# A transformer tower with routed experts: expert tiles of 512 and 256 rows, and a first group that waits for fewer loads

## What was changed

The table now holds 32 tiles of 512 rows and then 7 of 256. An expert's remainder of at most 256 rows becomes a small tile; where more than 32 full tiles are wanted, the surplus ones are cut in two small ones. Every step of a small tile works on two blocks of 128 rows in place of four, with the same weights; the small tiles lie outside the loop. The table takes 30 dependent steps on the VectorE in place of 16. At the start, the first group's transposes wait for x and the identity, and its first products for their own weight; the waits for all weights and constants move to the first uses behind it (`a_r`, `a_gate`, `a_mix`), and so do the biases of the experts. The loads of the attention's weights, and of the small constants, move from ACT's queue to SP's, behind the others there. The last lines of the code below also stand for the same cut to `n` rows in the other operations of a tile.

```diff
+    NF, EH = NB * T * 2 // ET, ET // 2
+    NT = NF + E - 1
...
+        def subtiles(t):
+            return ES if not isinstance(t[0], int) or number(t) < NF else ES // 2
+
+        def rows_of(t):
+            return subtiles(t) * P
+
+        def added(t, d):
+
+
+            j = number(t) + d + 1
+            if not isinstance(t[0], int):
+                return 16 * ES * j
+            return 16 * (ES * min(j, NF) + ES // 2 * max(j - NF, 0))
...
+            for dst, src in chunked(w_tok, a["L0_tok_w"]):
+                sp.dma_start(dst, src).then_inc(S["tok_in"], 16)
             loads = [
-                *chunked(w_tok, a["L0_tok_w"]),
                 *chunked(w_r, a["L0_attn_WrT"]),
...
+            later = [
+                *chunked(w_qkv[:, :, 0, 0:C], a["L1_attn_WqT"]),
+                *chunked(w_qkv[:, :, 1, 0:C], a["L1_attn_WkT"]),
+                *chunked(w_qkv[:, :, :, C:C + C // 2],
+                         a["L1_attn_WvT"].rearrange("p (two c) -> p two c", two=2)),
+            ]
+            bv = row(a["L1_attn_bv"]).to_broadcast([P, C])
+            later += [(b_raw[:, 0:C // 2], bv[:, 0:C // 2]),
+                      (b_raw[:, C // 2:C // 2 + C], row(a["L1_attn_bk"]).to_broadcast([P, C])),
+                      (b_raw[:, C // 2 + C:2 * C], bv[:, C // 2:C])]
+            for dst, src in later:
+                sp.dma_start(dst, src).then_inc(S["weights_in"], 16)
+            gaps = []
+            for n, name in enumerate(("L1_attn_gq", "L1_attn_gk")):
+                heads_in = a[name].rearrange("(c j d) -> j d c", j=HJ, d=HD)
+                gaps += [(gam[32 * j:32 * j + HD, n, :], heads_in[j]) for j in range(HJ)]
+            sp.wait_ge(S["gaps_zeroed"], 1)
+            for dst, src in gaps:
+                sp.dma_start(dst, src, allow_slow_non_contiguous=True).then_inc(S["weights_in"], 16)
+            sp.dma_start(b1_rows, a["L1_ffn_b1"].rearrange("e (m p) -> (e m) p", p=P)).then_inc(S["b1_in"], 16)
+            assert len(loads) + len(later) + len(gaps) == SP_LOADS, (len(loads), len(later), len(gaps))
...
+                sp.dma_start(ex[u][:, 0:subtiles(t), :],
+                             rows_in[bass.ds(at, rows_of(t)), :].rearrange("(p s) c -> p s c", s=subtiles(t)))\
                     .then_inc(e_rows_in[u], 16)
...
+                if isinstance(g, int) and g == 0:
+                    pe.wait_ge(S["ident_ready"], 1)
...
+                    pe.wait_ge(S["tok_in"], 16 * KC)
...
+            def expert_biases():
+                pe.wait_ge(S["b1_in"], 16)
+                nc.tensor.transpose(ps[0:P, 7, 0:E * FM], b1_rows,
+                                    ident[0:E * FM, 0:E * FM]).then_inc(S["b1_psum"], 1)
...
             def a_r(g):
+                if isinstance(g, int) and g == 0:
+                    pe.wait_ge(S["weights_in"], 16 * N_LOADS)
+                    pe.wait_ge(S["pool_consts"], 1)
+                    pe.wait_ge(S["dve_consts"], 1)
+                    pe.wait_ge(S["b1_ready"], 1)
...
-                for s in range(ES):
+                for s in range(subtiles(t)):
...
+                    x0, x1, x_rest = (x_hl[b][:, 0, 0:n_rows], x_hl[b][:, 1, 0:n_rows], x_lo[b][:, 0:n_rows])
+                    terms = [(w1_hi[b][:, 0, f], x0), (w1_hi[b][:, 1, f], x1), (w1_hi[b][:, 0, f], x_rest),
+                             (w1_lo[b][:, 0, f], x0), (w1_lo[b][:, 1, f], x1)]
                     for n, (w, x) in enumerate(terms):
-                        last = nc.tensor.matmul(ps[:, m % 4, :], w, x, start=(n == 0), stop=(n == len(terms) - 1))
+                        last = nc.tensor.matmul(ps[:, m % 4, 0:n_rows], w, x, start=(n == 0), stop=(n == len(terms) - 1))
...
             def a_gate(g):
+                if isinstance(g, int) and g == 0:
+                    expert_biases()
+                    act.wait_ge(S["weights_in"], 16 * N_LOADS)
+                    act.wait_ge(S["dve_consts"], 1)
...
-                *chunked(w_qkv[:, :, 0, 0:C], a["L1_attn_WqT"]),
-                *chunked(w_qkv[:, :, 1, 0:C], a["L1_attn_WkT"]),
-                *chunked(w_qkv[:, :, :, C:C + C // 2],
-                         a["L1_attn_WvT"].rearrange("p (two c) -> p two c", two=2)),
...
-            act.wait_ge(S["gaps_zeroed"], 1)
-            gaps = []
...
-            act.wait_ge(S["weights_in"], 16 * N_LOADS)
-            act.wait_ge(S["dve_consts"], 1)
-            act.dma_start(b1_rows, a["L1_ffn_b1"].rearrange("e (m p) -> (e m) p", p=P)).then_inc(S["b1_in"], 16)
-            act.wait_ge(S["b1_psum"], 1)
-            nc.scalar.activation(b1_cols, ps[0:P, 7, 0:E * FM], ACT.Copy).then_inc(S["b1_ready"], 1)
-            act.wait_ge(S["b1_ready"], 1)
-            act.dma_start(b1_columns.rearrange("(e p) m -> p e m", p=P),
-                          b1_cols.rearrange("p (e m) -> p e m", m=FM)).then_inc(S["b1_stored"], 16)
-            act.wait_ge(S["b1_stored"], 16)
...
+            init.link(nc.gpsimd.memset(ident[:, :], 0.0))
+            init.link(nc.gpsimd.affine_select(out=ident[:, :], in_=ident[:, :], compare_op=ALU.not_equal, fill=1.0,
+                                              base=0, pattern=[[-1, P]], channel_multiplier=1))
+            pool.sem_inc(S["ident_ready"], 1)
...
-            pool.wait_ge(S["weights_in"], 16 * N_LOADS)
-            pool.wait_ge(S["dve_consts"], 1)
...
                 if at_least(t, 1):
-                    pool.wait_ge(S["e_added"], 16 * ES * j)
+                    pool.wait_ge(S["e_added"], added(t, -1))
                 stand_alone(pool)
-                for s in range(ES):
+                for s in range(subtiles(t)):
...
+            def constants():
+                dve.wait_ge(S["weights_in"], 16 * N_LOADS)
+                dve.wait_ge(S["pool_consts"], 1)
+                for k in range(KC):
...
+                if isinstance(g, int) and g == 0:
+                    zeros()
...
+                if isinstance(g, int) and g == 0:
+                    constants()
...
+            link(nc.vector.tensor_scalar(n_less[:, :], n_tok[:, :], float(-EH), None, ALU.add))
+            nc.vector.tensor_tensor(over[:, :, :], per(n_tok[:, :], 0, [P, E, MAXT]), mth[:, :, :], ALU.is_gt)
+            link(nc.vector.tensor_tensor(over_half[:, :, :], per(n_less[:, :], 0, [P, E, MAXT]), mth[:, :, :],
+                                         ALU.is_gt))
+            nc.vector.tensor_reduce(units[:, 0:E], over_half[:, :, :], AX.X, ALU.add)
+            link(nc.vector.tensor_reduce(n_tiles[:, :], over[:, :, :], AX.X, ALU.add))
+            link(nc.vector.tensor_tensor(units[:, E:2 * E], n_tiles[:, :], units[:, 0:E], ALU.subtract))
+            link(nc.vector.tensor_tensor_scan(unit_end[:, :], one_row[:, :], units[:, :], 0.0, ALU.mult, ALU.add))
...
+            link(nc.vector.tensor_scalar(extra[:, :], unit_end[:, E - 1:E], float(-NF), 0.0, ALU.add, ALU.max))
+            link(nc.vector.tensor_scalar(extra2[:, :], extra[:, :], 2.0, None, ALU.mult))
+            late = slice(NF, NT)
+            link(nc.vector.tensor_tensor(is_split[:, :], nth_half[:, :], extra2[:, :].to_broadcast([P, E - 1]),
+                                         ALU.is_lt))
...
-                    nc.vector.tensor_tensor(h_lo[b][:, m, :], h_full[:, m, :], h_hi[b][:, m, :].bitcast(F32),
+                    nc.vector.tensor_tensor(h_lo[b][:, m, 0:n], h_full[:, m, 0:n], h_hi[b][:, m, 0:n].bitcast(F32),
                                             ALU.subtract).then_inc(S["e_hid_low"], 1)
...
+                    ey[b][:, 0:n, :], ps[:, 4:4 + n, 0:C],
+                    eb2[u][:, :].rearrange("p (o c) -> p o c", o=1).to_broadcast([P, n, C]), ALU.add))
+                exp_chain.link(nc.vector.tensor_tensor(ey[b][:, 0:n, :], ps[:, 4:4 + n, C:2 * C], ey[b][:, 0:n, :],
                                                        ALU.add))
                 exp_chain.end()
-                nc.vector.tensor_tensor(ey[b][:, :, :], ey[b][:, :, :],
-                                        eweight[u][:, :].rearrange("p (s o) -> p s o", o=1)
-                                        .to_broadcast([P, ES, C]), ALU.mult).then_inc(S["e_y"], 1)
+                nc.vector.tensor_tensor(ey[b][:, 0:n, :], ey[b][:, 0:n, :],
+                                        eweight[u][:, 0:n].rearrange("p (s o) -> p s o", o=1)
+                                        .to_broadcast([P, n, C]), ALU.mult).then_inc(S["e_y"], 1)
```

More of the change, by code:

```diff
@@ L218, in build_tower @@
         mth = buf[0][:, 0:E * MAXT].rearrange("p (e m) -> p e m", m=MAXT)
-        jth_i = sg("jth_i", [P, NT, E], I32)
-        jth = buf[1][:, 0:NT * E].rearrange("p (n e) -> p n e", e=E)
+        tile_i = sg("tile_i", [P, NT], I32)
+        pair_i = sg("pair_i", [P, E // 2, 2], I32)
+        odd_i = sg("odd_i", [P, E // 2, 2], I32)
+        over = buf[1][:, 0:E * MAXT].rearrange("p (e m) -> p e m", m=MAXT)
+        over_half = buf[2][:, 0:E * MAXT].rearrange("p (e m) -> p e m", m=MAXT)
+        n_less = sg("n_less", [P, E])
+        units = sg("units", [P, 2 * E])
```

(153 more changed lines are left out.)

67 lines of the change are left out of this document (18 added, 49 removed).

## The program it belongs to

```python
# x: 64 sequences of 256 frames, 192 channels; C = 192, E = 8 experts, F = 768
h = tok(x)                                   # pairs of frames, weighted by a softmax over the pair: 64 x 128 rows
h = h + rwkv(layernorm(h))                   # r, k, v products, a scan over time, output product
h = h + w_out @ gelu(w_in @ layernorm(h) + b)
h = h + attention(layernorm(h))              # 12 heads, layernorm of q and k
flat = layernorm(h).reshape(-1, C)           # 8192 rows
top_w, top_i = top_k(softmax(flat @ router_w.T), 2)
top_w = top_w / top_w.sum(-1, keepdims=True)
for e in range(E):
    w_e = sum(top_w * (top_i == e), axis=-1)[:, None]
    out = out + w_e * (gelu(flat @ w1[e] + b1[e]) @ w2[e] + b2[e])
h = h + out
```

## Where the time went without the edit

| | before |
|---|---|
| median of 3 runs (lowest to highest) | 1908.88 us (1908.26 to 1910.49) |
| the profiled execution: own time, span | 1922.8 us, 1921.0 us |
| busy over the span: PE, DVE, ACT, POOL | 86%, 77%, 64%, 40% |
| first matmul; last weights in, as the DVE's first use of them shows | 24.88 us; 18.48 us |
| last write of the table; first load of an expert's weights | 1303.31 us; 1311.56 us |
| first matmul of the expert stage | 1321.57 us |
| 1400 to 1577 us: PE, DVE, ACT, POOL busy; share of the DMA engines | 176.52, 160.76, 114.36, 130.65 us of 177; 0.71, 166 GB/s |
| load of x: from issue to landing, median | 4.5 us |

### One profiled run, no edit

One profiled execution on the slowest core, in us unless ns is written; L12 is line 12 of the kernel. 1 busy time (PEld: TensorE's weight loads), 2 busy tenths in 40 slices (PEclk: granted clock), 3 DMA queues, 4 the chain that ended last, 5 costly groups with the idle time before them and its releaser, 6 DMA issues.

```text
span 1921.0 us, 33537 instructions
## 1 busy us (share of the span) xinstructions
PE 1647.4 (86%) x10733; PEld 1250.7 (65%) x10733; DVE 1475.9 (77%) x2760; ACT 1220.4 (64%) x3205; POOL 770.9 (40%) x755
## 2 busy tenths in 40 slices
PE   1477989989999899999999877763999999999996
PEld 1243665666656666566566565542999999999885
DVE  3777788888888888888888743324998888899994
ACT  1134777778777776876787756543656665666661
POOL 0001023232341342332333222113577777777775
PEclk9689999999999999999999978656999999999998
DMA  4000011011110110110110000254677766766660
GB/s 111 24 18 11 23 37 44 33 45 35 39 47 25 39 47 25 39 47 33 37 41 26 23 32 21 70 164 137 169 166 161 182 156 151 181 159 153 162 150 1
DMA packets 123810, 147.19 MB, mean 77 GB/s; under 512 B 23025, under 2 KB 102370, under 8 KB 123746
## 3 DMA queue, kind: packets, MB, share of 16 engines
q1 hardware_dynamic: 90240, 114.08, 19.5%
q0 software_dynamic: 28608, 29.93, 8.4%
q10 hardware_dynamic: 4898, 2.37, 0.5%
HBM read 94.63 MB, written 48.14 MB: 74 GB/s over the span
## 4 chain that ended last, share of the span: by engine, by line
PE 68%; DVE 14%; ACT 7%; issue 6%; POOL 2%; another core or an unknown queue 1%; DMA 1%; ACTq 0%; SPq 0%; DVEq 0%; POOLq 0%
PE ps L820 12%; PE ps L833 9%; PE ps L595 7%; PE ps L496 5%; PE ps L670 5%; PE ps L835 4%; PE ps L582 3%; PE ps L483 3%; PE ps L500 3%; PE ps L699 2%; PE ps L686 2%; PE ps L628 2%; PE ps L616 2%; PE ps L587 2%; PE ps L801 2%
## 5 line engine op out<-in xcount | busy, mean ns | idle before, releaser
L1218 POOL DMA_INDIRECT out<-ey,etoken x156 | 277.4, 1778 | 156.8 <-DMA out<-ey,etoken 58.1
L959 ACT ACTIVATE probs<-ps,nmax 128x128 f32<-128x128 f32 x768 | 270.3, 386 | 48.7 <-DVE nmax L1433 45.9
L833 PE MATMUL ps<-w_hl,h_hi 128*128 128x384 f32 x936 | 274.3, 364 | 3.9 <-DVE ey L1669 3.8
L1097 ACT ACTIVATE h_full<-ps,eb 128x512 f32<-128x512 f32 x234 | 167.5, 716 | 161.5 <-PE ps L820 161.4
L835 PE MATMUL ps<-w_hl,h_lo 128*128 128x192 f32 x936 | 235.5, 252 | 0.0
L1433 DVE TENSOR_REDUCE nmax<-ps 128x6 f32<-128x768 f32 x128 | 121.4, 949 | 119.1 <-PE ps L670 86.3
L833 PEld LDWEIGHTS ps<-w_hl,h_hi 128*128 128x128 f32 x936 | 177.3, 189 | 5.4 <-issue 5.4
L835 PEld LDWEIGHTS ps<-w_hl,h_lo 128*128 128x128 f32 x936 | 180.4, 193 | 0.0
L959 ACT ACTIVATION_READ_ACCUMULATOR probs<-ps,nmax 128x1 f32 x768 | 174.4, 227 | 0.0
L1208 POOL TENSOR_TENSOR w_lo<-w_raw,w_hi 128x1536 fp32r<-128x1536 f32 x39 | 157.5, 4037 | 36.0 <-ACT w_hi L1078 36.0
L1098 ACT ACTIVATE h_hi<-ps,eb 128x512 fp32r<-128x512 f32 x234 | 168.7, 721 | 0.0
(11 more groups left out here) (249 smaller groups left out, 3878.5 us busy)
## 6 DMA issues: line engine op xcount, KB each, us to landing
w_raw<-in_L_ffn_w SPq DMA_DIRECT2D x39, 576.0 KB, 4.7
ex<-expert_rows_in SPq DMA_DIRECT2D x39, 528.0 KB, 5.4
w_raw<-in_L_ffn_w SPq DMA_DIRECT2D x39, 384.0 KB
w_raw<-in_L_ffn_w SPq DMA_DIRECT2D x78, 192.0 KB
xt<-in_x SPq DMA_DIRECT2D x16, 768.0 KB, 4.5
expert_rows_in<-xt SPq DMA_DIRECT2D x17, 528.0 KB
hA_kept<-hA SPq DMA_DIRECT2D x16, 384.0 KB
out<-resC SPq DMA_DIRECT2D x16, 384.0 KB, 2.6
```

Source lines behind the costliest of these rows:

```text
L833: nc.tensor.matmul(ps[:, 4 + s, 0:2 * C], h_hi[b][:, m, q], w2_hl[b][:, m, :], start=(m == 0), stop=False)
L959: last = nc.scalar.activation(probs[:, t % 2, HJ * c + j, :], ps[:, 4 + j, c * P:(c + 1) * P], ACT.Exp, bias=nmax[:, t, j, c:c + 1], accum ...
L1097: nc.scalar.activation(h_full[:, m, :], ps[:, m % 4, :], ACT.Gelu, bias=eb1[u][:, m:m + 1])
L1218: nc.gpsimd.indirect_dma_start(total, bass.IndirectOffsetOnAxis(ap=etoken[u][:, s:s + 1], axis=0), ey[b][:, s, :], None, bounds_check=NB * ...
```

## Measured

The kernel now needs 2.5% less time.

| | before | changed |
|---|---|---|
| median (lowest to highest) | 1908.57 us (1908.1 to 1910.49) | 1861.72 us (1859.11 to 1864.09) |
| ratio, 95% interval | | 0.9746 (0.9734 to 0.9758) |
| span of the profiled execution | 1921.0 us | 1859.1 us |

46.9 us less, 2.5%; 1853 us were forecast, in a range of 1838 to 1868. The two spans differ by 61.9 us, more than the times: the profiled execution of before ran 14 us above its median, with 19.7 us of waits of VectorE in the last rounds of the tower that have no releaser in the trace. For the start, the traces of the experiments are therefore used beside it.

A forecast was written before the change was run, and what follows sets the result against it. The prediction took the start's chain of waits and PE in the full tiles as bounds, with VectorE partly held by GpSimd's split in half tiles. Gains: 17 + 35 + 3 = 55 us, giving 1853 us, range 1838 to 1868.

The forecast's parts named there:

- The start: From the first difference of x to the first mixing: mixing starts near 30 us instead of 46.84, 17 us gained, all on the path.
- A tile of 512 rows: Expert stage before the change: one full tile takes 14.52 us, with PE never idle in it.
- A small tile: Expert stage, half tile: 9.5 us, so 7 times 5 us, 35 us gained; weights are still loaded and split for every tile.
- Weight loads as the bound: Small tiles: late weight loads bind them; without loads a tile falls from about 11 to about 9 us, 1846 to 1851 us.
- TensorE's share: PE's part of a half tile in the expert stage: some 7.5 us, not expected to be reached as the tile's time.
- The drain behind the last tile: End of the kernel: loses a half of its product and two of its four scatters, 3 us gained.
- The longer table of tiles: Building the table of tiles: grows by about 5 us inside a slack of 8.
- Slower, a small tile above 17.5 us: Seven small tiles, weight loads and GpSimd's split in unbuffered sequence: 21 us lost, about 1915 us; chance of slower 0.02.

## Review

### Why the prediction was right in sum and wrong in one term

The main cause of the measured 46.9 us: the earlier start of the first group gives 17 us, and the seven tiles of 256 rows give about 30 us (17.1 and 31.2 us, each part measured alone). The second part stays behind the forecast because GpSimd's split of a weight, 4.1 us in every tile, holds VectorE for 3.7 us in a small tile: without the split the kernel took 13 us less.

- **The start, forecast 17 us: the size holds, partly by luck, as its parts do not.** The prediction put x in SBUF at 8 us and took 22 us for the way from the first difference to the mixing, one store of bias columns (2 us) shorter than before. The trace has x at 6.22 us and the way at 19.9 us, since the biases' transposition also stood before the first transposes: these began 2.74 us behind the first difference, and now 1.02 us. So the mixing came 20.7 us earlier (46.84 to 26.13 us). The forecast took the gain at the mixing for the gain at the end. With the changed start alone the kernel took 1893.57 against 1910.69 us, 17.1 us less, and by the traces the last group's router products came 16.9 us earlier. The rest was given back in the first rounds: with the changed start alone the shift was 19.0 us at the first mixing, and 16.7 us at the third group's scan and again at the fifteenth's. One place is seen in the changed kernel: a wait added before the first Gelu kept ScalarE's table load (1.28 us) behind the first product, and TensorE then waited 2.20 us and not 0.86. With that wait moved these 1.3 us came back there, but the kernel's time of 1859.94 us could not be told from 1861.72; where the rest goes stays open.
- **A tile of 512 rows, 14.52 us on TensorE: right.** The full tiles run unchanged in the changed kernel (1732.45 to 1746.97 us, 14.52).
- **A small tile, forecast 9.5 us, is the step that failed: it takes 11.5 us.** The prediction named the right mechanism, work per tile that does not shrink and VectorE standing still beside GpSimd's split, but it mis-sized the term: it charged the mean time of one instruction of before, the last product, 2.83 us, which is 0.56 us plain in a small tile and so 2.3 us of hold. In the full tiles of before the hold cost nothing: with it VectorE was busy 160.8 us of 177 in which TensorE was busy 176.5. It was also larger there than that one instruction shows, some 2.8 us a tile: 1.9 on the last product (2.83 against 0.96 us), 0.6 and 0.4 on two operations of 4 elements (739 and 524 ns in the mean, 160 and 170 where no split ran). In a small tile VectorE's own work is 36 us in five steps, 7.2 us each (measured with the split and the loads taken away), and the hold adds 3.7 us each: 54.3 us busy in 57.5; with 0.6 us idle this is the 11.5. Without the split the kernel took 1848.55 us, 13 us less than the changed one (ratios 0.9680 and 0.9746). Not all of the 13 us need be VectorE's own time: TensorE's granted clock also rose, from 0.85 to 1.00 in these steps, and how much came that way was not separated. A higher clock alone gave nothing: without the loads it was 0.94, and the five steps took the same 57.4 us.
- **Weight loads as the bound: not the first one.** With no loads for the small tiles the kernel took 1864.52 us beside 1910.69, no gain (0.9761). They come second: without the split a small tile took 9.1 us and ScalarE waited for weights; with neither loads nor split it took 1842.20 us, another 6.4 us less, a small tile then took 7.9 us, and TensorE was busy 97%. The forecast of some 7.5 us for TensorE's share was close.
- **The drain behind the last tile, forecast 3 us: about 6.** From the first sum of the last tile to the end before took 14.5 us (1906.53 to 1921.0), now 8.7 us (1850.44 to 1859.1).
- **The longer table of tiles, forecast 5 us in a slack of 8: it held, closely.** From the last group's first scatter to the table's last write it takes 9.9 us instead of 4.0. The first load of an expert's weights is issued behind the scatters as before, now 2.6 us after the table's last write (1279.45, 1282.02) and 8.3 us before.
- **Slower, a small tile above 17.5 us: did not come.** The weights are buffered twice, and the longest step between the first products of two small tiles is 15.1 us (1760.9 to 1776.0, with a full tile's second products in it; else 14.4). The 1915 us named for this case do not follow from its own terms: 21 us lost and 17 + 3 gained give about 1910.

In the sum, 17 was forecast and 17.1 measured for the start, 38 was forecast and 31.2 measured for the tiles alone (1879.53 against 1910.69 us). The traces of before and after show how the tiles' part is made up. From the first products of the last full tile to the end it is 31.7 us there (144.0 to 112.3): the five steps between small tiles gave 16.1 us (73.5 to 57.4) where 25 were forecast, and the other two tiles with the drain 15.6 us where 13 were. So the drain made good a part of what the small tiles missed.

The Trainium skill, page SBUF — State Buffer, section Who interferes with whom, says that a VectorE instruction with two inputs in SBUF and a GpSimd instruction that reads SBUF exclude each other, one of them waiting for all of the other. The traces agree: without the loads the subtraction of the second weight took 5.44 us beside a split of 4.07 us, and 1.36 us where no split ran. By that rule a small tile would take VectorE's 7.2 us and the 4.1 us together, an estimate of 11.3 us; 11.5 us were measured, of which the hold was 3.7.

### What to carry over

When tiles are cut smaller, list for each engine the work that does not shrink, and add what another engine's fixed instruction blocks on it in full, not its average wait in the large tile: a hold that was hidden in slack comes out when the slack goes. A bound that an experiment takes away without effect can still be the second one; take both away before it is dismissed. An earlier start is worth what is left of it some rounds later, so it is read at the end of the stage and not at its beginning.

### What the runs showed besides

- An instruction held by GpSimd's split is shown as busy, not as waiting: a sum of 2 elements reads 4.58 us, and without the split 0.16. The list of waits does not name it; it shows only in means that differ between equal shapes.
- A held instruction of VectorE can be shown to start first (1799.41 against 1799.55 us for the split without the loads, 1799.30 against 1799.80 in the changed kernel) and ends last all the same. The order of the starts does not tell who waits.
- TensorE's granted clock fell where it had idled in the small tiles: 0.85 in the mean of the five steps, and 0.50, the lower level of 1.2 GHz, from 1828 to 1832 us, after 2.61 us of waiting for VectorE. Second products of 384 columns took 0.57 us there beside 0.36. The mean was 0.94 without the loads, and 1.00 without the split.
- GpSimd's subtraction, cut from 1536 elements to 2 for the runs without the split, still took 1.05 us in the mean with the loads and 0.96 without.
